# Scan stage: the last step of softplus moved from VectorE to TensorE and ScalarE, the last columns of h kept by SyncE's DMA queue and not by GpSimd

## The edit

TensorE adds ww into the bank as a fourth sum, and ScalarE copies the bank plus one into dt, at the end of its work for the state. VectorE has no part in softplus any more. SyncE issues a DMA of six columns for each state (272 of them, none for the last chunk), on three semaphores, and GpSimd's copies are gone. Three semaphores of the opening part are merged into others, which frees their numbers.

```diff
+KEPT, KEPT_RING = (NCH - 1) * N, 3
...
-        carry_kept = sem("carry_kept")
+        carry_kept = [sem(f"carry_kept_{q}") for q in range(KEPT_RING)]
...
+            def keep_carry(g):                                   # SyncE
+                sp.wait_ge(scanned, KT * (g + 1))
+                sp.dma_start(carry[:, g % N, :], h[:, g % H_RING, :, T - 1], allow_slow_non_contiguous=True) \
+                    .then_inc(carry_kept[g % KEPT_RING], 16)
...
                     if c or p:
                         spread_b(c, p)
+                    for g in range(c * N + 2 * p - 4, c * N + 2 * p - 2):
+                        if 0 <= g < KEPT:
+                            keep_carry(g)
...
-            def keep_carry(g):                                   # GpSimd
-                n, slot = g % N, (g - 1) % H_RING
-                last = h[:, slot:slot + 2, :, T - 1] if slot + 1 < H_RING else h[:, ::-2, :, T - 1]
-                pool.wait_ge(scanned, KT * (g + 1))
-                pool.tensor_copy(carry[:, n - 1:n + 1, :], last).then_inc(carry_kept, 2)
...
             for step in STEPS:
-                if is_state(step - 1) and step % 2 == 0:
-                    keep_carry(step - 1)
...
+            def finish_softplus(m, i):                           # ScalarE
+                act.wait_ge(softplus_added, 4 * (KT * m + i + 1 - KT))
+                wait(act, du_ready, KT * (m - 1))
+                act.activation(dt[:, m % 2, i, :], delta_bank(m, i)[:, :], ACT.Copy, bias=1.0).then_inc(dt_ready, 1)
...
+                    if k == KT - 1 and (made := piece(g, FINISH_AT)):
+                        finish_softplus(*made)
...
-            def finish_softplus(m, i):                           # VectorE
-                item = KT * m + i
-                dve.wait_ge(one_plus_exp, item + 1)
-                dve.wait_ge(softplus_added, 3 * (item + 1 - KT))
-
-                wait(dve, decay_ready, KT * N * (m - 1))
-                wait(dve, du_ready, KT * (m - 1))
-                dve.scalar_tensor_tensor(dt[:, m % 2, i, :], ww[:, i % 2, :], 1.0, delta_bank(m, i)[:, :], ALU.add, ALU.add) \
-                    .then_inc(dt_ready, 1)
...
-                    wait(dve, carry_kept, (g - H_RING) // 2 * 2 + 2)
+                    kept = g - H_RING
+                    if 0 <= kept < KEPT:
+                        dve.wait_ge(carry_kept[kept % KEPT_RING], 16 * (kept // KEPT_RING + 1))
...
-                    if k == 3 and (made := piece(g, FINISH_AT)):
-                        finish_softplus(*made)
...
                 if made := piece(g, LOG_AT):                     # TensorE
                     add_to_delta(*made, exp_neg_done, ee)
+                    add_to_delta(*made, one_plus_exp, ww)
```

More of the change, by code:

```diff
@@ L344, in vmamba_then_s6 @@
         taps_spread = sem("taps_spread")
-        row_set = sem("row_set")
         pads_zeroed = sem("pads_zeroed")
@@ L361, in vmamba_then_s6 @@
         u_stored = [sem(f"u_stored_{q}") for q in range(2)]
-        A_exped = sem("A_exped")
         first_rest = sem("first_rest")
@@ L597, in _ @@
                 sp.dma_start(xr[:, at], x[0, :, at]).then_inc(arrived, 16)
-            sp.wait_ge(pads_zeroed, 1)
+            sp.wait_ge(pads_zeroed, 2)
             sp.dma_start(p_xp[C:C + 1, :, :], inner.rearrange("o (h w) -> o h w", w=PW)).then_inc(edge_in, 16)
@@ L814, in _ @@
         def _(pool):
-            pool.memset(one_row[:, :], 1.0).then_inc(row_set, 1)
+            pool.memset(one_row[:, :], 1.0).then_inc(pads_zeroed, 1)
             pool.memset(p_xp, 0.0).then_inc(pads_zeroed, 1)
@@ L955, in _ @@
             act.wait_ge(decay_rates_in, 16)
-            act.activation(aneg[:, :], aneg[:, :], ACT.Exp).then_inc(A_exped, 1)
+            act.activation(aneg[:, :], aneg[:, :], ACT.Exp)
             act.preload_act_table(ACT.Sqrt)
-            act.wait_ge(pads_zeroed, 1)
+            act.wait_ge(pads_zeroed, 2)
             for i in range(IMAGE_PIECES):
@@ L1372, in _ @@
             dve.tensor_tensor(dsum[:, :], dps[:, :, 0], dps[:, :, 1], ALU.add)
-            dve.wait_ge(A_exped, 1)
+            dve.wait_ge(padded_ready, 1)
             dve.tensor_scalar(aneg[:, :], aneg[:, :], -1.0, None, ALU.mult)
@@ L1648, in _ @@
             pe.wait_ge(conv_weights_in, 48)
-            pe.wait_ge(row_set, 1)
+            pe.wait_ge(pads_zeroed, 1)
             for (first, last), to in zip(TAP_GROUPS, TAP_BANKS):
```

## The computation

```python
delta = jax.nn.softplus(dt_r @ W_delta + b_delta)        # (b, L, 768)

def step(h, inps):
    u_t, dt, B_t, C_t = inps
    dA = jnp.exp(dt[:, :, None] * A)                     # A: (768, 16)
    h = dA * h + (dt * u_t)[:, :, None] * B_t[:, None, :]
    y = jnp.einsum('bdn,bn->bd', h, C_t) + Dv * u_t
    return (h, y)
```

## Where the time went without the edit

| | |
|---|---|
| median of 3 runs | 2759.59 us (2747.68 to 2760.14) |
| the profiled execution | 2735.29 us, span 2733.1 us on the slowest core |
| VectorE (DVE) busy | 2570.5 us, 94% |
| ScalarE (ACT) busy | 2349.6 us, 86% |
| TensorE (PE) busy | 2281.1 us, 83% |
| GpSimd (POOL) busy | 2249.6 us, 82% |
| scans of the stage, first and last start | 154.0 and 2258.8 us |
| in the stretch from 400 to 2000 us: VectorE, ScalarE, GpSimd busy | 1595.55, 1522.10, 1600.00 of 1600 us |

### Its profile

How to read it: one execution, slowest core, us unless ns; L and a number is a source line. 1 busy time by engine, 2 the same in 40 slices (tenths; PEclk the granted TensorE clock), 3 DMA queues, 4 the chain that set the end, 5 groups by cost and what they waited for, 6 DMA issues and landing times. The chain is left out here.

```text
span 2733.1 us, 43397 instructions; the slowest of 8 cores (2706.7 to 2733.1 us)
## 1 busy us (share of the span) xinstructions
PE 2281.1 (83%) x13640; PEld 1676.2 (61%) x13640; DVE 2570.5 (94%) x2469; ACT 2349.6 (86%) x3909; POOL 2249.6 (82%) x895
## 2 busy tenths in 40 slices
PE   6988888888888888888888888888888678887699
PEld 3656666666666666666666666666666556544598
DVE  7899999999999999999999999999999997798853
ACT  5679999999999999999999999999999888487621
POOL 2079999999999999999999999999999994432320
PEclk9999999999999999999999999999999999897588
DMA  4431211111121111112112121121212226345730
GB/s 108 118 111 52 62 44 63 48 51 59 44 67 55 44 59 51 59 44 74 54 61 66 44 78 50 57 62 52 67 39 63 78 101 197 112 171 211 247 109 9
DMA packets 71610, 214.43 MB, mean 78 GB/s; under 512 B 11532, under 2 KB 16534, under 8 KB 70423
## 3 DMA queue, kind: packets, MB, share of 16 engines
q1 hardware_dynamic: 67012, 198.34, 22.6%
q0 software_dynamic: 3392, 12.98, 1.5%
q10 hardware_dynamic: 980, 0.34, 0.1%
HBM read 135.70 MB, written 75.92 MB: 77 GB/s over the span
## 5 line engine op out<-in xcount | busy, mean ns | idle before, releaser
L850 POOL TENSOR_TENSOR arena<-arena 128x1536 f32<-128x1536 f32 x575 | 1969.4, 3491 | 117.3 <-DVE arena L1419 117.3
L1444 DVE TENSOR_TENSOR_SCAN arena<-banks,carry,arena 128x512 f32<-128x512 f32 x1728 | 2046.6, 1262 | 9.0 <-ACT banks L1111 5.7
L1820 PE MATMUL banks<-cst,arena 128*128 128x128 f32 x10584 | 1350.6, 276 | 344.5 <-DVE arena L1444 166.0
L1820 PEld LDWEIGHTS banks<-cst,arena 128*128 128x128 f32 x10584 | 1170.0, 141 | 761.8 <-DVE arena L1444 565.6
L1111 ACT ACTIVATE banks<-arena,aneg 128x512 f32<-128x512 f32 x1728 | 1195.8, 692 | 110.1 <-DVE arena L1444 107.5
L1123 ACT ACTIVATE arena<-banks,cct 128x384 f32<-128x384 f32 x1152 | 649.8, 564 | 6.4 <-PE banks L1820 4.0
L1815 PE MATMUL banks<-arena,cst 128*128 128x512 f32 x612 | 315.0, 597 | 0.7 <-ACT arena L1027 0.7
L1555 DVE TENSOR_TENSOR_SCAN arena<-arena 128x768 f32<-128x768 f32 x66 | 118.7, 1823 | 5.2 <-ACT arena L1247 2.4
L829 POOL TENSOR_TENSOR arena<-arena 128x1024 f32<-128x1024 f32 x51 | 122.8, 2408 | 0.0
L2005 PE MATMUL banks<-y_hi,w 128*128 128x384 f32 x384 | 112.7, 369 | 2.4 <-DVE y_low L1593 2.4
L1961 PE MATMUL banks<-arena 96*128 96x384 f32 x288 | 110.6, 541 | 3.6 <-DVE arena L1535 3.5
(11 more groups left out here) (185 smaller groups left out, 1822.0 us busy)
## 6 DMA issues: line engine op xcount, KB each, us to landing
arena<-bc_d SPq DMA_DIRECT2D x144, 512.0 KB, 3.7
h_d<-arena SPq DMA_DIRECT2D x96, 384.0 KB, 2.4
y_d<-arena SPq DMA_DIRECT2D x17, 768.0 KB, 6.5
arena<-y_d SPq DMA_DIRECT2D x17, 768.0 KB, 6.4
arena<-u_d SPq DMA_DIRECT2D x35, 256.0 KB, 3.6
z_d<-arena SPq DMA_DIRECT2D x27, 256.0 KB, 2.1
arena<-z_d SPq DMA_DIRECT2D x9, 768.0 KB, 7.5
arena<-u_d SPq DMA_DIRECT2D x34, 128.0 KB, 3.8
```

The source lines that it names most:

```text
L850: pool.tensor_tensor(dbu[:, g % DBU_RING, ks, :], du[:, c % 2, ks, :], b, ALU.mult).then_inc(dBu_ready, 1)
L1444: dve.tensor_tensor_scan(h[:, g % H_RING, k, :], DA[k % 2][:, :], dbu[:, g % DBU_RING, k, :], carry[:, n, k:k + 1], ALU.mult, ALU.add).the ...
L1820: return pe.matmul(to, of, ident, start=first, stop=True, is_transpose=True, skip_group_check=True)
```

## A guess before measuring

VectorE and GpSimd were taken to set the scan stage's pace together; VectorE loses 59 us, GpSimd only 22 us and then binds alone. With a few us less mutual waiting, 24 us are saved: 2,735 us, range 2,712 to 2,760.

## Measured

Slower: a run takes 2.4% more time than it did.

The changed kernel takes 2791.64 us (median of 6 runs, 2789.10 to 2835.76); six runs of the kernel before have a median of 2749.84 us (2722.88 to 2760.14). The ratio is 1.0236, 95% interval [1.0202, 1.027]: slower, by some 64 us on a kernel of 2725 us.

What follows compares the result with a forecast made beforehand.

Steps and rivals of the forecast that it cites:

- TensorE gets 102 matmuls of 0.6 us beside 17% idle time.: Scan stage, TensorE: the fourth sums were taken as 102 matmuls of 0.6 us fitting into 17% idle time, not binding.
- fill the hole that VectorE's instruction left.: Scan stage, ScalarE: 102 copies of about 0.58 us fit the idle time behind VectorE's removed 0.58 us softplus instruction.
- should catch up within a state: Scan stage, ScalarE: where it lags, a decay and scaling pair takes 1.08 us, not 1.18, so lag vanishes within a state.
- The gain of 24 us: Scan stage: GpSimd, rid of 144 copies of 0.15 us, gains 22 us; with less mutual waiting the stage shrinks 24 us.
- SyncE's transfers: Last columns by DMA: 768 4-byte elements, 22 to 67 ns each, about 1 to 3 us, with 14 us until needed.
- The way to the other side: Scan stage: ScalarE's third softplus instruction delays each scan 0.8 us, minus 0.58; about 20 us slower, 2,782 us; slower by over 0.5%: 0.10.

## Afterwards

### Why the prediction was wrong

The measured outcome is 2.4% slower, and its main cause is the fourth sum on TensorE: with it taken out alone, the scan stage (first scan to last, median of the eight cores) fell from 2171.6 to 2109.8 us, where it was 2105.7 before the change, and ScalarE's waits for turned blocks of h fell from 61.7 to 2.5 us. The forecast was 0.9% faster.

**"TensorE gets 102 matmuls of 0.6 us beside 17% idle time."** This step failed first, and twice. A sum of 128x512 in fp32 is two matmuls: before the change 102 items of three sums stand in the profile as 612 matmuls, after it 102 items of four as 816. One sum takes 1.02 us with its operand ready (0.86 us from its start to the start of the next matmul) and 1.13 us behind a wait, not 0.6, which is the length of one of its two matmuls. The Trainium skill, "FP8 and Floating Point Precision", section "TensorE Precision Notes", counts four passes through the array for a true fp32 product; the profile shows two instructions for it and not the passes within each, and agrees in so far as one fp32 sum is more than one matmul. And the idle time was averaged over places with different limits. In the trace before, a state takes some 7.3 us; two windows of that length, with the busy time of TensorE, its weight loads, VectorE, ScalarE and GpSimd, the granted clock, and the DMA share and GB/s:

```profile
1287.60:1294.90 7.30, 5.72 (x40) 4.16 (x39) 7.30 (x8) 6.72 (x13) 7.30 (x3) 1.00 0.03 4
1294.90:1302.20 7.30, 7.14 (x47) 5.19 (x45) 7.30 (x7) 7.30 (x14) 7.30 (x4) 1.00 0.23 75
```

From 1251 to 1302 us TensorE is busy for 7.13 to 7.29 us in every second such window, which is just where the fourth sum went; the idle time lies in the windows between. The sum stands in TensorE's list ahead of the turning of h, on which ScalarE's next scaling waits. A full sum there whose operand was long ready made the stage 33.7 us longer, a sum of 16 of the 512 columns that waits for ww 20.7 us, the full sum with its wait 61.8 us (49.3 us where VectorE kept the finish). Moved into the next state, where TensorE never waited for ww, the full sum made the stage longer still, 2210.5 us.

**ScalarE's copies "fill the hole that VectorE's instruction left."** The last step of softplus, dt, moved from VectorE to a copy on ScalarE. The hole was there, 0.58 us of ScalarE for each item, and the copy is no longer than it. But the hole was not all: dt gates the next tile's delta on TensorE, and that gates ScalarE's absolute value. VectorE had finished dt after the fourth scan, so that the delta was ready when ScalarE came to it (3.3 us of waiting in the whole stage). Finished at the end of ScalarE's own work for the state, dt leaves no time for the round trip: ScalarE waited 51.5 us for delta. Without the fourth sum, with the finish on ScalarE, the stage was 4 us longer than before by the median of the cores (11 us on the slowest core, which stands apart from the others). The 59 us taken from VectorE came back as 55.1 us of waiting for ScalarE's decays (5.7 us before), so this step took away the whole gain but made little of the loss.

**ScalarE "should catch up within a state".** It does catch up: behind such a wait its pair of decay and scaling takes 1.08 us and not 1.18. The decays have two banks, though, so VectorE is never more than two scans away from ScalarE, and a hole of 1.31 us in ScalarE cost it 1.00 us before there was anything to catch up with.

**The gain of 24 us, GpSimd's share, which then sets the pace.** VectorE and GpSimd were both full to within 0.3% before, and that reading was right; that both set the pace was not. With only the last columns moved to SyncE and softplus left as it was, GpSimd was relieved of 22 us and the kernel took 1.001 times as long (stage 3.2 us shorter): VectorE's list had not become shorter. The term could come in only if VectorE's did as well, and it did not.

**SyncE's transfers** of the last columns were judged rightly as harmless, with the cost in packets overestimated: the page after has 213,248 packets more, which is 272 x (768 + 16), and the share of the queue rose from 22.6% of 2733.1 us to 28.6% of 2787.5 us on 16 engines, 13 ns a packet. In the six other kernels with the same transfers the same sum gives between 8 and 22 ns, so it is no fixed price; the prediction assumed 22 to 67. It had taken that from a queue of 980 packets as the only one with small packets, but the page before counts 11,532 packets under 512 B. The Trainium skill, "DMA: Bandwidth & Descriptors", section "Rules for kernel authors", says that a last dimension which is strided lowers to one descriptor per element; the count of 784 packets for 768 elements agrees, but for 16 more.

**The way to the other side** was named correctly, the fourth sum and the next delta held up by ScalarE's third softplus instruction, and priced at 0.8 us an item less the 0.58 us saved, 20 us in all, with a small chance. (The base of 2,759.59 us and 20 us make 2,780, not 2,782.) Measured, the stage lost 65.9 us over 102 items, 0.65 us an item, so the holding up was 1.23 us. It is uneven: from one absolute value to the next an item took 14.70 us before, and four in a row from 1259.89 us on in the trace after took 15.36, 15.91, 16.39 and 15.91 us; the stretches without softplus give a part back. What the price lacked was the full work of the fourth sum: the finish with its late delta cost about what VectorE had saved, 4 us more, and the fourth sum came on top with 61.8 us, 0.61 us an item.

Not tried: a finish earlier in ScalarE's state, with the sums ahead of the second turned block. Whether the 4 us of the finish would then turn into a gain stays open, and so does how VectorE's waits divide between ScalarE's own 0.48 us for the copy and the late delta. The DMAs were tried alone only beside the old softplus, not by taking them out of the changed kernel.

### What to carry to other kernels

Work taken from the busiest engine is won only if the engines that take it over have the time in the very state where it lands, ahead of what the busiest engine waits for; read busy time in windows as short as one turn of the loop, not from the page's average. Count the instructions that one call becomes (here two matmuls for each fp32 sum of 512 columns) before pricing it. An instruction whose result makes a round trip through another in-order engine should stay on the engine that comes to it early: moved to the end of the list that waits for the answer, it turned a hidden latency into a wait here (3.3 us of waiting for delta before, 51.5 us after). And a difference of a few us between two kernels should be read on all cores of a trace: one slow core made 4 us look like 11.

### What the runs showed of the hardware that was not expected

A narrow fp32 matmul saves less than its width suggests: the two matmuls of the 16-column sum took 0.40 us together against 1.02 us for 512 columns, 39% of the time for 3% of the columns (0.25 against 0.86 us from the start to the start of the next matmul), with the granted clock at 1.00 in both. Element-wise DMAs of 4 bytes, 784 packets in a transfer of 3 KB, landed in 2.1 us (4.0 at the most) and added between 8 and 22 ns of a DMA engine for each packet, by the kernel that they ran in; 272 of them, in place of GpSimd's 144 copies, left the kernel's time where it was, at 1.001 [0.9985, 1.0036].
